# Issuing half of the moves of the turned blocks from ScalarE

**Trace summary.** The page is one execution under the profiler, slowest core; times in us unless marked ns, Lnnn a source line. Parts: engine busy times, 40 slices in busy tenths (PEclk is TensorE's granted clock), DMA queues, the critical chain, the costliest instruction groups (busy, mean ns, idle before and its releaser), DMA issues.

```text
span 425.3 us, 6450 instructions; the slowest of 8 cores (421.8 to 425.3 us)
## 1 busy us (share of the span) xinstructions
PE 402.2 (95%) x2302; PEld 343.8 (81%) x2302; DVE 281.4 (66%) x582; ACT 213.4 (50%) x366; POOL 301.5 (71%) x274
## 2 busy tenths in 40 slices
PE   5986999999999999999999999999999997999995
PEld 2875999888888789888888888778888895787785
DVE  3599987857484775758485857747584655765654
ACT  4313466636363655646464546536564644556421
POOL 1492888877696979877797969778697964557800
PEclk8998999999999999999999999999999999899999
DMA  8952031442522244442425243432524120211001
GB/s 195 313 155 56 2 124 52 105 94 46 129 73 53 80 117 100 103 98 43 131 74 124 62 85 91 101 87 43 131 74 125 51 99 2 74 59 42 0 2 49
DMA packets 29663, 36.60 MB, mean 86 GB/s; under 512 B 4160, under 2 KB 21568, under 8 KB 29632
## 3 DMA queue, kind: packets, MB, share of 16 engines
q1 hardware_dynamic: 29632, 36.20, 32.1%
HBM read 27.01 MB, written 0.52 MB: 65 GB/s over the span
## 4 chain that ended last, share of the span: by engine, by line
PE 70%; DVE 9%; SPq 7%; DMA 6%; ACT 3%; issue 3%; POOL 1%; DVEq 0%; ACTq 0%
PE ps_m L550 8%; PE ps_m L552 7%; PE ps_m L551 7%; SPq L354 7%; PE ps_t L624 6%; PE ps_s L550 6%; PE ps_s L552 6%; PE ps_s L551 5%; PE ps_o L653 5%; PE ps_o L650 4%; PE ps_o L651 4%; DMA p<-in_xT 3%; PE ps_m L670 3%; PE ps_m L671 3%; PE ps_m L675 3%
## 5 line engine op out<-in xcount | busy, mean ns | idle before, releaser
L453 POOL TENSOR_SCALAR p<-p,row_inv 128x896 f32<-128x896 f32 x64 | 65.4, 1027 | 56.1 <-DVE row_inv L1134 56.1
L884 ACT ACTIVATE p<-p,neg_max 128x896 f32<-128x896 f32 x64 | 67.0, 1047 | 48.5 <-DVE neg_max L1129 48.4
L890 ACT CAST pT_hi<-ps_t 128x512 fp32r<-128x512 f32 x79 | 44.3, 584 | 61.8 <-PE ps_t L624 61.8
L1126 DVE CUSTOM_DVE_ANT_0 p<-ps_s,mask 128x896 f32<-128x896 f32 x64 | 68.9, 1076 | 3.4 <-PE ps_s L552 3.4
L1139 DVE TENSOR_TENSOR pT_lo<-ps_t,pT_hi 128x512 fp32r<-128x512 f32 x79 | 54.3, 688 | 19.3 <-ACT pT_hi L890 18.3
L550 PE MATMUL ps_s<-k_hi,q_hi 128*128 128x512 f32 (+1 forms) x128 | 50.6, 395 | 3.3 <-DVE q_lo L1112 3.3
L552 PE MATMUL ps_s<-k_hi,q_lo 128*128 128x512 f32 (+1 forms) x128 | 48.1, 376 | 0.0
L551 PE MATMUL ps_s<-k_lo,q_hi 128*128 128x512 f32 (+1 forms) x128 | 47.9, 374 | 0.0
L459 POOL TENSOR_TENSOR pM_lo<-pM_lo,pM_hi 128x512 fp32r<-128x512 f32 x33 | 42.3, 1298 | 5.7 <-ACT pM_hi L898 5.7
L624 PEld LDWEIGHTS ps_t<-ident,p 128*128 128x128 f32 x316 | 38.1, 140 | 9.0 <-POOL p L453 1.6
L624 PE MATMUL ps_t<-ident,p 128*128 128x128 f32 x316 | 45.0, 273 | 0.0
(11 more groups left out here) (266 smaller groups left out, 1119.8 us busy)
## 6 DMA issues: line engine op xcount, KB each, us to landing
stage<-in_wq SPq DMA_DIRECT2D x18, 512.0 KB, 4.5
pM_lo<-p_blocks SPq DMA_DIRECT2D x176, 48.0 KB, 2.0
stage<-in_wo SPq DMA_DIRECT2D x16, 512.0 KB, 4.4
stage<-in_wk SPq DMA_DIRECT2D x8, 256.0 KB, 4.3
stage<-in_wv SPq DMA_DIRECT2D x4, 512.0 KB, 4.4
p<-in_xT SPq DMA_DIRECT2D x4, 256.0 KB, 6.0
p<-in_xT SPq DMA_DIRECT2D x2, 512.0 KB, 9.1
stage<-in_wv SPq DMA_DIRECT2D x2, 256.0 KB, 6.7
```

The lines of the kernel that those rows point to most:

```text
L453: nc.gpsimd.tensor_scalar(p[:, s % 2, h, :], p[:, s % 2, h, :], row_inv[:, s % 2, h:h + 1], 1.0, ALU.mult, ALU.mult).then_inc(normed, 1)
L884: nc.scalar.activation(p[:, s % 2, h, :], p[:, s % 2, h, :], ACT.Exp, bias=neg_max[:, s % 2, h:h + 1], scale=SCALE, accum_out=row_sum[:, s ...
L890: nc.scalar.copy(pT_hi[:, k % 2, :], ps_t[:, k % 2, :]).then_inc(pT_hi_done, 1)
L1126: nc.vector.tensor_tensor_reduce(p[:, j, h, :], ps_s[:, h % 2, 0:KEYS], mask[:, s % I, :], 1.0, MASKED, ALU.add, ALU.max, row_max[:, j, h: ...
```

**Starting point.**

| what | us |
|---|---|
| median of 3 runs (lowest to highest) | 426.99 (426.51 to 427.5) |
| the profiled execution: its time | 427.28 |
| the same: span of the slowest core (core 3) | 425.3 |
| busy: TensorE (PE), share of the span | 402.2, 95% |
| busy: VectorE (DVE) | 281.4, 66% |
| busy: ScalarE (ACT) | 213.4, 50% |
| busy: GpSimd (POOL) | 301.5, 71% |
| granted TensorE clock, mean of core 3 | 0.987 of full speed |

**Task.**

```python
q = q * cos + _rotate_half(q) * sin          # k likewise; k, v repeated 4 times over the heads
scores = jnp.einsum('bhqd,bhkd->bhqk', q, k) / jnp.sqrt(jnp.asarray(D, q.dtype))
band = jnp.abs(i - j) < WINDOW
scores = jnp.where(band[None, None], -jnp.inf, scores)
attn = jax.nn.softmax(scores, axis=-1)
out = jnp.einsum('bhqk,bhkd->bhqd', attn, v)
...
x = _layernorm(x + attn_out)
x = _layernorm(x + ffn(x))     # ffn: x W_base + b + sum over experts of weight * (x A) B
```

**Change tried.** The loop of `move` on SyncE keeps the first half of the source groups (8 of 16 DMAs). A new function `move_too` issues the other 8 from ScalarE, with a semaphore of its own, between the cast of the last step's attention output (`o_high`) and the first weight cast (`split_high`). Whoever waited for `moved` now waits for both semaphores.

```diff
-                for a in range(BLOCKS):
+                for a in range(BLOCKS // 2):
                     for b in range(BLOCKS):
                         rows, to = slice(a * BLOCK, (a + 1) * BLOCK), slice(b * BLOCK, (b + 1) * BLOCK)
                         sp.dma_start(pM_raw[to, :, a * H * BLOCK:(a + 1) * H * BLOCK],
...
+            def move_too(s):
+
+                act.wait_ge(blocks_turned, H * (moved_until(s) + 1))
+                if moved_until(s):
+
+                    act.wait_ge(*used(MOVED * moved_until(s) - 1))
+                for a in range(BLOCKS // 2, BLOCKS):
+                    for b in range(BLOCKS):
+                        rows, to = slice(a * BLOCK, (a + 1) * BLOCK), slice(b * BLOCK, (b + 1) * BLOCK)
+                        nc.scalar.dma_start(pM_raw[to, :, a * H * BLOCK:(a + 1) * H * BLOCK],
+                                            p_blocks[rows, :, b].rearrange("p t h r -> p t (h r)")).then_inc(moved_too, 16)
+
             def moved_high(s, t):
                 m = moved_tile(s, t)
-                act.wait_ge(moved, 16 * BLOCKS * BLOCKS * (moved_until(s) + 1))
+                act.wait_ge(moved, 8 * BLOCKS * BLOCKS * (moved_until(s) + 1))
+                act.wait_ge(moved_too, 8 * BLOCKS * BLOCKS * (moved_until(s) + 1))
...
                 if s:
                     o_high(s - 1)
+                if has_moved(s):
+                    move_too(s)
                 if todo and not is_light(s):
                     split_high(*todo.pop(0))
...
             def turn_blocks(s, h):
                 dve.wait_ge(normed, s * H + h + 1)
 
-                dve.wait_ge(moved, 16 * BLOCKS * BLOCKS * moved_until(s))
+                dve.wait_ge(moved, 8 * BLOCKS * BLOCKS * moved_until(s))
+                dve.wait_ge(moved_too, 8 * BLOCKS * BLOCKS * moved_until(s))
```

More of the change, by code:

```diff
@@ L222, in attention_ffn @@
                                                                sem("pM_split"), sem("pM_used"))
+        moved_too = sem("moved_too")
         o_ready, oT_hi_done, oT_split = sem("o_ready"), sem("oT_hi_done"), sem("oT_split")
```

**Estimate beforehand.** The prediction took TensorE to bound the kernel where the change acts; 11 steps x (4 - 0.8) us of stall is 35 us, and 427 + 35 gives 462 us, slightly less with slack: 460 us, range 438 to 482.

**Effect.** The kernel became slower: 512.01 us (504.59 to 513.1, 4 runs) against 426.75 us for the kernel before in the same session.

A forecast was written before the change was run, and what follows sets the result against it.

The forecast's parts named there:

- That the change makes the kernel slower: Whole kernel: issues early in ScalarE's order delay TensorE in 11 steps; 460 us, slower by over 0.2% at chance 0.90.
- What bounds the stretch: Middle of the kernel, where the change acts: TensorE busy 70.01 of 72 us, about 2 us idle to win back.
- 0.8 us per step: Start of the next step on TensorE: turned tiles landing some 5 us sooner win at most this, estimated from 2 us idle.
- The price of an issue on ScalarE: Eight DMAs on ScalarE after the blocks at 123.1: SyncE's 0.70 us each, or 0.6, lasting until 128.1 to 128.7.
- The path: Behind the issues: casts, first exponential, VectorE's reciprocal, addition into y ending near 132.0, then TensorE's projection, almost 4 us late.
- The stall: TensorE's projection in each of 11 steps: 4 us late, less 0.8 us won back, 35 us lost in all.
- The rival named for the other side: ScalarE's order: an issue costs almost nothing, some 0.5 us per step come back, 422 us; faster by over 0.2%: chance 0.07.

**Why the prediction was wrong in size.**

The main cause of the outcome: eight DMA issues, with the wait for the blocks ahead of them, hold ScalarE for almost 7 us near the start of 11 of the 16 steps; TensorE, which was busy nearly all the time, stalls behind it for 44 us in all, and runs its matmuls at a lower clock after each stall (402.2 us of busy time became 421 to 424 us on the four cores that lost least clock, and 437.8 us on the slowest). The same hold made of eight casts, with no DMA on ScalarE, took 488.7 us against 428.5, and with nine casts 500.0 against 427.5; the change took 512.0 against 426.75 and, on another chip, 498.4 against 427.5. So a loss of 60 to 72 us comes without any DMA on ScalarE, and the change lost 71 us where no core showed a deeper clock. The further 14 us of the 512.0 go with that deeper clock on some pairs of cores, and its cause stays open.

- That the change makes the kernel slower, by holding ScalarE early in each step until TensorE has to wait, held. The forecast was 460 us (438 to 482), the result 512.01 us: a loss of 85 us where 33 were forecast.
- What bounds the stretch: TensorE, with 2 us of idle time in 72. This held. Nothing that other engines gain can be worth more than that. The moved tiles did come early (ScalarE's wait for them, 34.9 us before, fell out of its list) and it bought nothing. The prediction had taken off 0.8 us per step for this, out of TensorE's 2 us of idle time; but in the kernel before TensorE's waits for these tiles come to only 1.0 us in 3 waits (us in total, times, longest us):

```profile
PE ps_o L653 <- POOL pM_lo L459: 1.0, 3, 0.6
```

- The price of an issue on ScalarE was taken from SyncE's row, 0.6 to 0.7 us. It measured 0.63 us (median of 88, 0.60 to 1.52), and the eight of a step took 5.4 to 5.5 us in seven steps. This held. In the other four steps they took 6.4 to 6.7 us.
- The path was said to run through ScalarE's exponential and VectorE's reciprocal to the addition into `y`, and so to the projection on TensorE that needs its bank. This held for 5 of the 11 steps. In the other 6, TensorE stalls sooner, at the third head's scores, for `q_lo`, the low part of the queries, which GpSimd makes from ScalarE's cast `q_hi`. The prediction looked at one such step and did not follow the cast past ScalarE. Before, that `q_lo` was ready only 1.5 us ahead of its use (125.34 against 126.81), no more slack than `y` had. These stalls are the longer ones, 3.6 to 6.0 us against 2.3 to 4.3. The rows of before (start us, us, engine, line, operation; 124.04 + 1.30 is 125.34):

```profile
124.04 1.30 POOL L447 TENSOR_TENSOR q_lo<-rope_a,q_hi 128x512 fp32r<-128x512 f32 x1 [0.73 <-ACT q_hi L870]
...
126.81 0.47 PE L550 MATMUL ps_s<-k_hi,q_hi 128*128 128x512 f32 x1
```

- The stall was sized at 4 us per step and then cut by 0.8 for idle time to be won back: 35 us. It measured 43.9 us on the slowest core, 4.0 per step, with nothing off, and 45.6 to 49.3 us on the four cores with the higher clock. On the other chip, where the change took 498.4 us, it was 50.6 us on the slowest core and 45.7 to 50.6 us over all; four of its steps had slow issues there too (about 7 us for eight). This term was too small by 9 to 15 us.
- The clock is the term that failed most: the prediction had none. The sum took each matmul at its old duration. On the core with the shortest span (488.3 us), busy time for the same 2302 matmuls came to 421.2 us, 19 us more than the 402.2 before; on the slowest core to 437.8 us, 35.6 us. When the stall was filled with matmuls of no use, 50 us of them, the clock stayed at 0.984 to 0.999 and the kernel took 482.5 us. So the loss of clock came from TensorE standing still. The page "TensorE: Matmul & The Clock Gate" of the Trainium skill (Part 1) says that the array drops to 1.2 GHz after an idle stretch and gets 2.4 GHz back with sustained work; the rows agree, with a granted clock of 0.61 in the 4 us behind a stall and 1.00 after them.
- In the profiled execution of the change four cores (0, 1, 6 and 7), whose spans are some 14 us longer (502.5 us on the slowest against 488.3 us on the fastest core), also had stretches of 10 to 20 us in which TensorE was busy nearly throughout and the clock stayed at 0.81. The matmuls of 512 columns then started every 0.26 us in place of 0.23. The page "TensorE: Matmul & The Clock Gate" of the Trainium skill (Part 1) tells of a limiter at 13/16 of the clock for a whole die, once three of its cores run dense matmuls. The value fits, 0.81. The rest does not fit these rows: the kernel before is denser, on all eight cores, and held 0.98 to 0.99; and the four slow cores were two on each die. On the other chip, where the change took 498.4 us, no core's mean clock was below 0.92, so it is no fixed price of the change; and one execution with eight casts in place of the issues had it too (clocks of 0.84 to 0.89 on cores 0 to 3).
- The rival named for the other side, that an issue costs ScalarE almost nothing and the kernel takes 422 us, was wrong as expected. That the second queue itself costs the time was tested by keeping the queue and moving the issues: eight issues later in ScalarE's order took 438.5 us against 428.5. The page "DMA: Bandwidth & Descriptors" of the Trainium skill (section "Issuing engines are not separate DMA queues") says that issuing from several engines only saves the time of the sequencer that issues. The runs agree: a DMA of the move landed 2.0 us after its issue (median) from SyncE before, and from either queue after, and what the split moved was 5 us of issuing in each step, from SyncE, which computes nothing, to an engine on whose results the others wait.

**What to carry to other kernels.**

Issuing a DMA takes the engine's turn, here 0.63 us each, although no busy time shows for it; so before giving issues to a compute engine, write down for each instruction behind them who uses its result and how long before its use it is ready today, through every engine on the way. Where TensorE is full, take the smallest of these slacks off the hold, and count the rest as lost; then add the clock, since here the stalls of about 4 us took nearly half as much again (19 us of busy time on top of 46 us of stall, on the same core), and on the slowest core more (35.6 on 43.9). A slack also means that the loss is not proportional: four issues in place of eight cost 23.5 us in place of 71 to 85. Where a stall can't be avoided, useless matmuls in it can be worth their time: here 50 us of them left the kernel at 482.5 us, against 498.4 and 512.0 without.

**What the runs showed of the hardware that was not expected.**

- A stall of 4 us lowered the granted clock only when TensorE began to work again: in the step looked at on core 3 it read 1.00 from 138 to 141 us, with no matmul in them, and 0.50 from 142 to 145 us, with TensorE busy throughout.
- The changed kernel had mean clocks of 0.83 to 0.95 over its cores and executions in one session and 0.93 to 0.95 in another, and took 512.0 and 498.4 us, while the kernel before differed by under 1 us between them (426.75 and 427.54). The kernel with stalls was the less repeatable one.
- The eight issues of a step took 5.4 us on ScalarE in most steps, but 6.4 to 7.1 us in four of 11. SyncE's eight took 5.1 us in most steps and 5.6 to 6.7 us in the same four. No cause was looked for.
